# Sums inverted on GpSimd and maxima negated on ScalarE in a top-k attention kernel

## The edit

The inverse of the pair's sums is computed by GpSimd, as the sums to the power of minus one, just before it scales `post`. ScalarE negates the pair's maxima just before the exponentials, and waits for its own result. The masked sums are released by a semaphore of their own (`s_sum`), and so are the maxima of the first round (`s_max`) and the inverses (`s_inv`). Where a wait was for the inverse, it is now for the tile's sum (or, for tiles without a mask, its exponential); VectorE waits, before it writes a sum again, for the inverse of the pass before.

```diff
+def pickies(n):
+    first = (TOPK - MKV) // ROWS
+    return n // TILES * (TILES - first) + max(n % TILES - first, 0)
...
+                pool.memset(minus_one[:, :], -1.0).then_inc(s_set, 1)
...
+            def summed(eng, n):
+                if width(n % TILES) > TOPK:
+                    eng.wait_ge(s_sum, pickies(n + 1))
+                else:
+                    exp_done(eng, n)
...
                 if last >= 0:
-                    act.wait_ge(s_r, pairs(last))
+                    summed(act, last)
...
+            def act_negate(act, n):
+                act.wait_ge(s_max, highs(n + 2))
+                act.mul(nmax[:, n % TILES:n % TILES + 2], top[:, n % TOPS:n % TOPS + 2, 0], -1.0).then_inc(s_nmax, 1)
+                act.wait_ge(s_nmax, highs(n + 2) // 2)
...
                 if not is_low(n):
-                    act.wait_ge(s_nmax, highs(n + 2) // 2 if n % 2 == 0 else highs(n + 1) // 2)
+                    if n % 2 == 0:
+                        act_negate(act, n)
                     act.activation(powers(n), scores(n), ACT.Exp, bias=column(nmax, n)).then_inc(s_e, 1)
...
-            def dve_inverse(dve, n):
-                wait(dve, s_spost, n + 2 - TILES)
-                pair = slice(n % TILES, n % TILES + 2)
-                dve.reciprocal(rtotal[:, pair], total[:, pair]).then_inc(s_r, 1)
...
                     if not is_low(n):
                         dve.wait_ge(s_dve, at[n])
-                    at[n] = link(dve.max(top[:, n % TOPS, 0:8], remaining(n, 0)))
+                        dve.max(top[:, n % TOPS, 0:8], remaining(n, 0)).then_inc(s_max, 1)
+                    else:
+                        at[n] = link(dve.max(top[:, n % TOPS, 0:8], remaining(n, 0)))
...
-                        dve.wait_ge(s_dve, at[n])
+                        if r == 8 and not is_low(n):
+                            dve.wait_ge(s_max, highs(n + 1))
+                        else:
+                            dve.wait_ge(s_dve, at[n])
...
-                    if r == 8 and picky and not is_low(both[0]):
-                        a = both[0] % TOPS
-                        dve.tensor_scalar(nmax[:, t:t + 2], top[:, a:a + 2, 0], -1.0, None, ALU.mult).then_inc(s_nmax, 1)
...
                     dve.wait_ge(s_dve, at[n])
-                    at[n] = link(dve.scalar_tensor_tensor(
+                    wait(dve, s_inv, (n - TILES) // 2 + 1)
+                    dve.scalar_tensor_tensor(
                         out=powers(n), in0=scores(n), scalar=top[:, n % TOPS, c:c + 1], in1=powers(n),
-                        op0=ALU.is_le if is_low(n) else ALU.is_ge, op1=ALU.mult, accum_out=column(total, n)))
-                if picky:
-                    dve.wait_ge(s_dve, at[picky[-1]])
-                else:
-                    exp_done(dve, both[1])
-                dve_inverse(dve, both[0])
+                        op0=ALU.is_le if is_low(n) else ALU.is_ge, op1=ALU.mult,
+                        accum_out=column(total, n)).then_inc(s_sum, 1)
...
             def pool_spost(pool, n):
-                pool.wait_ge(s_r, pairs(n))
+                if n % 2 == 0:
+                    summed(pool, n)
+                    summed(pool, n + 1)
+                    wait(pool, s_spost, n + 2 - TILES)
+                    pair = slice(n % TILES, n % TILES + 2)
+                    pool.tensor_tensor(rtotal[:, pair], total[:, pair], minus_one[:, :], ALU.pow).then_inc(s_inv, 1)
+                    pool.wait_ge(s_inv, n // 2 + 1)
```

More of the change, by code:

```diff
@@ L60, in wides @@
     return n // TILES * (TILES - EARLY) + max(n % TILES - EARLY, 0)
-def pairs(n):
-    return n // 2 + 1
+def pickies(n):
+    first = (TOPK - MKV) // ROWS
+    return n // TILES * (TILES - first) + max(n % TILES - first, 0)
 def packed(t):
@@ L251, in attention @@
         oT = sb("oT", [P, NC_H, P])
+        minus_one = sb("minus_one", [P, 2])
         gT = oT[:, :, :].rearrange("p c i -> p (c i)").rearrange("p (f t) -> p f t", f=FC)
@@ L322, in _ @@
                                    pattern=[[-H, ROWS]], channel_multiplier=1).then_inc(s_set, 1)
-                pool.wait_ge(s_set, 9)
+                pool.wait_ge(s_set, 10)
                 pool.affine_select(out=own[:, :], in_=own[:, :], compare_op=ALU.is_ge, fill=0.0, base=H - 1,
@@ L332, in _ @@
                     dve.memset(chunk[:, :, :], 0.0)
-                dve.wait_ge(s_set, 10)
+                dve.wait_ge(s_set, 11)
                 dve.wait_ge(s_diag, 16 * 2 * ROWS)
@@ L354, in attention @@
         s_elow = sem("s_elow")
-        s_r = sem("s_r")
+        s_sum = sem("s_sum")
+        s_inv = sem("s_inv")
         s_spost = sem("s_spost")
```

## The computation

```python
dots = jnp.einsum('bhid,bhjd->bhij', q, k) * SCALE      # j: 32 memory keys + 256
dots = jnp.einsum('bhij,hk->bkij', dots, pre)           # heads are mixed
dots = jnp.where(causal[None, None], neg, dots)
vk = jax.lax.top_k(dots, TOPK)[0][..., -1:]             # TOPK = 64
dots = jnp.where(dots < vk, neg, dots)
attn = jax.nn.softmax(dots, axis=-1)
attn = jnp.einsum('bhij,hk->bkij', attn, post)          # mixed again
out = jnp.einsum('bhij,bhjd->bhid', attn, v)
```

## The kernel as it stood

| | before |
|---|---|
| time, median of 3 (lowest to highest) | 4894.12 us (4885.38 to 4898.77) |
| profiled execution: its time / span | 4892.4 / 4890.7 us |
| mean granted TensorE clock | 0.797 |
| whole span, busy: PE / DVE / ACT / POOL | 3807.7 / 4119.2 / 2062.4 / 1046.9 us |
| 60 to 3880 us (the attention passes), busy: PE / DVE / ACT / POOL | 2975.29 / 3688.91 / 1764.76 / 891.68 us |
| PE idle before the products with `spost` (L555), ended by it | 305.4 us |
| POOL idle before `spost` (L796), ended by the reciprocal (L644) | 1209.8 us |
| ACT idle before the exponentials (L609), ended by the negation (L704) | 409.5 us |

### Its profile

One profiled execution on the slowest core, in us unless ns is written; L12 is line 12 of the kernel. 1 busy time (PEld: TensorE's weight loads), 2 busy tenths in 40 slices (PEclk: granted clock), 3 DMA queues, 4 the chain that ended last, 5 costly groups with the idle time before them and its releaser, 6 DMA issues. The chain is left out here.

```text
span 4890.7 us, 88213 instructions
## 1 busy us (share of the span) xinstructions
PE 3807.7 (78%) x22038; PEld 2713.4 (55%) x22038; DVE 4119.2 (84%) x24352; ACT 2062.4 (42%) x6762; POOL 1046.9 (21%) x2760
## 2 busy tenths in 40 slices
PE   5777777777777787777777877777777758898688
PEld 3555555555555555555555555555555447665477
DVE  4999999999999999999999999999999632366522
ACT  2444444444444444444444444444444323323133
POOL 1222222222222222222222222222222121011210
PEclk8887778788877777787877788887777759877699
DMA  2111111111111111111111111111111010000000
GB/s 78 25 27 26 26 25 24 24 24 24 25 25 26 25 25 26 25 26 25 24 25 25 24 26 26 24 24 24 25 26 26 11 38 1 1 1 1 1 1 18
DMA packets 176827, 110.28 MB, mean 23 GB/s; under 512 B 74946, under 2 KB 173380, under 8 KB 176324
## 3 DMA queue, kind: packets, MB, share of 16 engines
q1 hardware_dynamic: 176324, 104.64, 12.2%
HBM read 16.52 MB, written 2.10 MB: 4 GB/s over the span
## 5 line engine op out<-in xcount | busy, mean ns | idle before, releaser
L701 DVE MATCH_REPLACE8 left<-top,left 128x112 f32<-128x112 f32 (+16 forms) x4064 | 1010.0, 254 | 0.0
L715 DVE MAX8 top<-left 128x8 f32<-128x104 f32 (+17 forms) x3808 | 853.0, 263 | 3.3
L555 PE MATMUL bank<-spost,e 128*128 128x128 f32 (+15 forms) x2816 | 599.8, 351 | 305.8 <-POOL spost L796 305.4
L796 POOL TENSOR_SCALAR spost<-post,rtotal 128x128 f32<-128x128 f32 x1024 | 428.2, 428 | 1678.6 <-DVE rtotal L644 1209.8
L548 PE MATMUL bank<-gathered,pre 128*128 128x40 f32 (+31 forms) x2048 | 573.5, 402 | 214.3 <-DMA gathered<-dots 172.5
L555 PEld LDWEIGHTS bank<-spost,e 128*128 128x128 f32 (+15 forms) x2816 | 426.0, 209 | 475.7 <-POOL spost L796 360.5
L548 PEld LDWEIGHTS bank<-gathered,pre 128*128 128x128 f32 x2048 | 396.7, 231 | 362.6 <-DMA gathered<-dots 229.3
L604 ACT COPY mixed<-bank 128x136 f32<-128x136 f32 (+19 forms) x640 | 201.4, 336 | 786.6 <-PE bank L548 451.7
L715 DVE MAX8 top<-left_again 128x8 f32<-128x92 f32 (+27 forms) x1792 | 514.4, 326 | 0.0
L625 ACT COPY pT<-bank 128x128 f32<-128x128 f32 (+11 forms) x1536 | 324.4, 261 | 247.5 <-PE bank L555 240.7
L701 DVE MATCH_REPLACE8 left_again<-top,left_again 128x92 f32<-128x92 f32 (+13 forms) x1344 | 398.0, 301 | 0.0
(11 more groups left out here) (206 smaller groups left out, 6828.0 us busy)
## 6 DMA issues: line engine op xcount, KB each, us to landing
gathered<-dots SPq DMA_DIRECT2D x32, 144.0 KB
gathered<-dots SPq DMA_DIRECT2D x32, 140.0 KB
gathered<-dots SPq DMA_DIRECT2D x32, 136.0 KB
v<-in_mem_v SPq DMA_DIRECT2D x33, 128.0 KB, 2.2
gathered<-dots SPq DMA_DIRECT2D x32, 132.0 KB
gathered<-dots SPq DMA_DIRECT2D x32, 128.0 KB
ew<-in_ew SPq DMA_DIRECT2D x16, 256.0 KB, 5.3
gathered<-dots SPq DMA_DIRECT2D x32, 124.0 KB
```

What stands on the lines that cost most here:

```text
L555: last = nc.tensor.matmul(post_bank[n % 2][base(k):base(k) + m, k * P:(k + 1) * P], powers(n)[:, j:j + m], spost[:, n % 2, :], start=True, ...
L701: at[n] = link(dve.match_replace(to, top[:, n % TOPS, r - 8:r], remaining(n, r - 8), TAKEN))
L715: at[n] = link(dve.max(top[:, n % TOPS, r:r + 8], remaining(n, r)))
L796: pool.tensor_scalar(spost[:, n % 2, :], post[:, now[n // TILES], :], column(rtotal, n), 1.0, ALU.mult, ALU.mult).then_inc(s_spost, 1)
```

## On the chip

The kernel needs nearly the same time, 0.35% less.

| | before | after |
|---|---|---|
| time, median of 6 (lowest to highest) | 4889.14 us (4880.16 to 4898.77) | 4871.93 us (4869.29 to 4877.57) |
| ratio after / before, 95% interval | | 0.9965 (0.9952 to 0.9979) |
| span of the profiled execution | 4890.7 us | 4871.1 us |
| mean granted TensorE clock | 0.797 | 0.789 |
| busy DVE / ACT / POOL | 4119.2 / 2062.4 / 1046.9 us | 4004.1 / 2158.2 / 1384.1 us |

What follows compares the result with a forecast made beforehand. VectorE was taken to bound the attention passes, busy 3,688.9 of 3,820 us. 4,894 - 93 saved + 20 coming back = 4,821 us, put at 4,815 as the drain may vanish wholly; range 4,775 to 4,855 us.

Steps and rivals of the forecast that it cites:

- What leaves VectorE's queue: Attention passes, VectorE: removed reciprocals free 67 us at masked and 5 us at unmasked pairs, negations 21 us; together 93 us.
- What comes back: Late in a pass, where VectorE awaits ScalarE's exponentials: 0.3 us more for each of two pairs in 32 passes, about 20 us.
- The way to a slower kernel: TensorE and ScalarE, ordered behind the scaled projection, return 0.57 us per pair to VectorE: 292 us, about 5,090 us; slower 0.03.

## Review

### Why the prediction was right in direction and wrong in size

The direction was right: VectorE bounds most of a pass, and 4889.14 us became 4871.93 us, a ratio of 0.9965 (0.9952 to 0.9979). But 79 us were forecast, and the time lies 17 us above the upper end of the range of 4,775 to 4,855 us.

**What leaves VectorE's queue: right, a little low.** The prediction expected 72 us from the reciprocals and 21 us from the negations, 93 us in all. VectorE's busy time fell by 115.1 us; with the inversion alone moved it fell by 86.7 us, with the negation alone by 20.3. From the start of a pair's second mask to the next work of VectorE behind the sums it took a median of 0.54 us before and 0.36 after, so the full 0.19 us went, with the wait ahead of the reciprocal, where 0.15 had been taken. Some 22 us of the 115.1 came from an instruction that was not changed: at a pair's start VectorE takes the smaller of two halves of each tile's scores (a two-input minimum), and its 640 runs took 189.7 us before and 167.9 after (296 and 262 ns each). Other groups of VectorE grew by a few us each.

**What comes back: the step that failed.** The prediction held that neither GpSimd's power nor ScalarE's negation stands in front of VectorE, except late in a pass, where VectorE already waited for ScalarE's exponentials (46 waits, 49.6 us); there it allowed 0.3 us more at two pairs in 32 passes, 20 us. The waits became 160.4 us, 110.8 more. It took a wait of 49.6 us for a small thing, where it was the sign of a second path as long as VectorE's own. That no other engine came near VectorE's 3,688.9 us of busy time did not speak against this: the path runs over TensorE, ScalarE, GpSimd and a DMA in turn, so no engine's busy time shows it.

**Main cause.** (Mask 19 is the instruction with which VectorE multiplies the exponentials of tile 19 by its mask.) A chain leaves VectorE at the masks of tiles 18 and 19, goes through the inverse, GpSimd's scaled projection and TensorE's product with it, the query and key products, the scores of the next pass, their eviction, gather and mixing, and comes back in the exponentials of tiles 26 and 28. In the kernel before it was so long that VectorE just waited for it, 20.9 us in all at mask 26 and 28.5 at mask 28. The change lengthened it: the power and the longer hand-over delayed TensorE's product by 0.67 us after mask 19 (1.25 to 1.92 us), each negation that ScalarE does on the way holds its exponential up by 0.23 us on average (from start to start), and the exponential of tile 26 came 1.40 us later after mask 19, mask 28 1.94 us later. Against that stand 2.27 us a pass saved ahead of mask 19; what VectorE saves between the two points is worth nothing, as it waits there anyway. With only the inversion at tile 18 and the negations at tiles 22 to 28 back on VectorE, the kernel took 4827.07 us, 45 us less than the changed one (51 when each is taken against the kernel before of its own occasion), and mask 28 stood 51.29 us after mask 19, as in the kernel before (51.32). So some 45 of the lost time were the price of five small operations a pass out of 27 (16 inversions and 11 negations).

**It is the place that costs, not the amount of work.** One additional power in each pass, 0.75 us long, cost 23 us (4895.05 us) when it was put at tile 18, about 32 times its length (17 us when each run is taken against the kernel before of its own occasion), and nothing (4872.6 us) at tile 20. GpSimd was busy for 1384.1 of 4871.1 us in the changed kernel, so its load told nothing of this. What told it stood in the trace of the kernel before already: at the product of tile 18 TensorE had been idle for 4.68 us on average, waiting for the scaled projection, while that of tile 20 lay ready 5.24 us on average before TensorE, never idle there, took it up (means over 30 passes; 5.14 and 5.56 us in the changed kernel). The Trainium skill, Perfetto Trace Analysis, section Optimization Strategies, advises to optimise the engines that block the critical path while the matmul engine waits. The runs agree: the added power cost time where TensorE waited for GpSimd, and none where it did not wait.

**The two parts.** With the inversion alone moved the kernel took 4864.64 us, ratio 0.9949 (0.9933 to 0.9965); with the negation alone 4907.7 us, ratio 1.0033 (1.0019 to 1.0046). From mask 19 to mask 28 they made the way 0.93 and 0.97 us longer (52.25 and 52.29 us, where the kernel before has 51.32), and both together 1.94 us, so each has about half of the loss on the chain. Ahead of mask 19 the inversion saves 1.42 us a pass and the negation 0.53. So the inversion gains by itself and the negation loses: its 0.06 us in VectorE's queue are less than what it adds on ScalarE, in front of the exponentials.

**The way to a slower kernel** that the prediction named, a delay of 0.57 us at nearly every pair, 292 us, did not come. The delay of the product counts at one pair in each pass, that of tile 18, since the chain starts anew from VectorE in each.

**TensorE's clock is not the main cause.** The mean granted clock went from 0.797 to 0.789, but in the 30 us behind mask 21 it was 0.761 and 0.756, and the run of query and key products took 9.20 us in both kernels. In single passes the lower clock does show: where those 30 us had a mean granted clock of 0.73 instead of 0.78 of 2.4 GHz, the way from mask 21 to mask 27 took mostly 32.3 to 32.9 instead of 30.5 to 31.4 us in the changed kernel, and 30.6 to 31.8 instead of 29.4 to 29.9 us in the kernel before; at either clock the changed kernel is the slower one by more than 1 us. With the five operations back on VectorE it took 30.8 to 31.7 and 29.3 to 30.3 us, as before the change. Of 30 passes 12 had the lower clock before, 15 in the changed kernel and 9 with the five back, at some 1.7 us a pass, so by these counts, an estimate, the clock added about 5 us to the changed kernel and gave some 11 of the 45 us back. At the same clock the five operations were worth some 1.5 us a pass behind mask 21.

**Left open.** No run put the inversion at tile 18 back by itself. With the inversions at tiles 20 to 26 and the negations at tiles 22 to 28 back, the kernel had gained 11 us; with the inversion at tile 18 in place of those four it gained 34 more, so most of the 45 us seem to hang on that one inversion. The last mask of the first pass stood at 207.8 instead of 202.2 us in the changed kernel; the waits for exponentials in that pass rose from 0.7 to 10.0 us, and what lengthened them was not looked into. My first theory, which began the chain at tile 20, fell: with the inversions at tiles 20 to 26 and the same four negations back on VectorE the kernel took 4861.18 us, where I had expected 4,810 us.

### What to carry to other kernels

A wait of the bounding engine that is small in total (here 49.6 of 3,820 us) can be the end of a second path of equal length; before work is moved to an idle engine, follow that wait back to where the path leaves the bounding engine, and leave what lies on it alone. Work saved between the two ends of such a path gains nothing, and an operation added to it costs about its full latency, however idle its engine. To find the head, double one small operation at one place and at its neighbour: 23 us at one pair and 0 at the next said it at once. A trace can tell as much without a run: at the one place the next engine waits for the result, at the other the result lay ready for 5 us.

### What the hardware showed beside

The averages of a two-input VectorE instruction and of GpSimd's scaled projection both fell when the two no longer ran together. With the reciprocal on VectorE the projection ran beside the last of the two-input instructions that open a pair. That instruction is a minimum (L689 before, L702 after); it took 296 ns on average and the projection 428 ns. With GpSimd's power in between, the projection starts later, and they took 262 and 379 ns. Within a kernel it shows too: before, the 539 minima that overlapped a projection took 305 ns on average and the other 101 took 251 ns; after, the 32 that still overlapped one took 303 ns. With the negation alone moved the minimum stayed at 299 ns, with the inversion alone it took 273 ns. The groups of the kernel after, VectorE:

```profile
L701 DVE TENSOR_TENSOR left<-mixed 128x68 f32<-128x68 f32 (+19 forms) x640 | 168.2, 263 | 1.8 <-DVE mv L751 0.2
L702 DVE TENSOR_TENSOR left<-mixed 128x68 f32<-128x68 f32 (+19 forms) x640 | 167.9, 262 | 0.0
```

and those of the kernel before:

```profile
L689 DVE TENSOR_TENSOR left<-mixed 128x68 f32<-128x68 f32 (+19 forms) x640 | 189.7, 296 | 0.0
L688 DVE TENSOR_TENSOR left<-mixed 128x68 f32<-128x68 f32 (+19 forms) x640 | 166.6, 260 | 1.6
```

The Trainium skill, GPSIMD Engine Reference, section Key points, says that GpSimd shares its SBUF interfaces with VectorE and contends with its instructions of two SBUF inputs. These rows agree with it, here with 34 ns an instruction.
